# Second attention's pooling: scores from a 32-row or a 128-row product

### What does this kernel compute?

```python
def _L1_cond_ref(hidden, W1, b1, v, prompt_type_ids):
    attn_in = jnp.tanh(jnp.einsum('bsd,da->bsa', hidden, W1) + b1)   # 16 x 128 x 32
    scores = jnp.einsum('bsa,a->bs', attn_in, v)
    ...
    masked_scores = jnp.where(mask, scores[:, None, :], NEG_INF)
    p = jax.nn.softmax(masked_scores, axis=-1)
    pooled = jnp.einsum('bjl,bld->bjd', p, hidden) / cnt[..., None]
    return pooled
...
x = x + _L1_attn_ref(_L1_cond_ref(x, ...), Wq, Wk, Wv, Wg, Wo, gn_weight)   # 4 heads of 32, retention
```

### Which lines change?

The scores as a product of all 128 rows.

The tile `th` and the weights `vb` have 128 partitions in place of 32. `vb` has zeros in the last 96, and so is 64 KB of load in place of 16 KB. VectorE sets `th` to zero once, in `prepare`, in the course of the first layer's expert stage; tanh goes on writing its first 32 partitions, and its first call waits for the zeros. The product in `scores` has the same text and now covers 128 rows. Nothing is reordered.

```diff
-        self.th = sb("th", [A1, 2, P])
+        self.th = sb("th", [P, 2, P])
...
     def tanh(self, act, t):
         ge(act, self.d_u, t + 1)
         ge(act, self.d_sc, t - 1)
-        act.activation(self.th[:, t % 2, :], self.bank[5][0:A1, 0:P], ACT.Tanh, bias=self.nb1[:, 0:1], scale=-1.0).then_inc(self.d_th, 1)
+        if t == 0:
+            act.wait_ge(self.d_still, 1)
+        act.activation(self.th[0:A1, t % 2, :], self.bank[5][0:A1, 0:P], ACT.Tanh, bias=self.nb1[:, 0:1], scale=-1.0).then_inc(self.d_th, 1)
...
     def prepare(self, dve):
+        dve.memset(self.th[:, :, :], 0.0).then_inc(self.d_still, 1)
         self.load.wait(dve, "retention")
...
-        load.add("pooling", "vb", [A1, P])
+        load.add("pooling", "vb", [P, P])
...
-        "w1a": i["L1_cond_W1"], "vb": np.repeat(i["L1_cond_v"][:, None], P, 1), "b1a": i["L1_cond_b1"][:, None],
+        "w1a": i["L1_cond_W1"], "vb": np.repeat(np.pad(i["L1_cond_v"], (0, P - A1))[:, None], P, 1), "b1a": i["L1_cond_b1"][:, None],
```

More of the change, by code:

```diff
@@ L94, in __init__ @@
         (self.d_nb, self.d_u, self.d_th, self.d_sc, self.d_nm, self.d_e, self.d_r, self.d_pn, self.d_tp, self.d_pt, self.d_zp,
-         self.d_z) = (sem(n) for n in (
-             "d_nb", "d_u", "d_th", "d_sc", "d_nm", "d_e", "d_r", "d_pn", "d_tp", "d_pt", "d_zp", "d_z"))
+         self.d_z, self.d_still) = (sem(n) for n in (
+             "d_nb", "d_u", "d_th", "d_sc", "d_nm", "d_e", "d_r", "d_pn", "d_tp", "d_pt", "d_zp", "d_z", "d_still"))
         self.e_wo, self.e_st, self.e_sd, self.e_gp = (sem(n) for n in ("e_wo", "e_st", "e_sd", "e_gp"))
```

### Where does the old version spend its time?

How to read it: one execution, slowest core, us unless ns; L and a number is a source line. 1 busy time by engine, 2 the same in 40 slices (tenths; PEclk the granted TensorE clock), 3 DMA queues, 4 the chain that set the end, 5 groups by cost and what they waited for, 6 DMA issues and landing times.

```text
span 409.4 us, 10885 instructions
## 1 busy us (share of the span) xinstructions
PE 382.2 (93%) x3699; PEld 299.4 (73%) x3699; DVE 240.9 (59%) x1045; ACT 179.9 (44%) x565; POOL 146.3 (36%) x347
## 2 busy tenths in 40 slices
PE   5989999999999898999999989989999999999796
PEld 2544556556566588999999987868868877777695
DVE  3276787788788652222234636785456666676444
ACT  1336666567566551233252533111244555554453
POOL 1247878778778450000001051030023333333210
PEclk8699999999999899999999999999999999999999
DMA  8230000000076112433444320000000000000002
GB/s 271 74 112 10 14 8 9 15 10 10 15 241 223 43 41 85 150 129 123 140 155 154 83 75 2 0 2 0 2 2 1 2 2 1 3 2 0 2 26 79
DMA packets 18743, 23.69 MB, mean 58 GB/s; under 512 B 3042, under 2 KB 10370, under 8 KB 18690
## 3 DMA queue, kind: packets, MB, share of 16 engines
q1 hardware_dynamic: 17538, 21.83, 16.8%
q10 hardware_dynamic: 1152, 1.18, 0.9%
HBM read 21.96 MB, written 1.05 MB: 56 GB/s over the span
## 4 chain that ended last, share of the span: by engine, by line
PE 64%; issue 15%; DVE 9%; POOL 7%; ACT 3%; DMA 1%; POOLq 1%; SPq 0%; DVEq 0%; ACTq 0%
PE ps L559 14%; PE ps L456 8%; PE ps L439 7%; PE ps L566 7%; PE ps L628 6%; DVE nsh L919 5%; POOL rs L1250 4%; PE ps L1312 3%; POOL qk L1243 2%; PE ps L546 2%; PE ps L538 2%; PE ps L613 2%; DMA kt<-in_kt 1%; PE ps L432 1%; DVE nmh L919 1%
## 5 line engine op out<-in xcount | busy, mean ns | idle before, releaser
L919 DVE CUSTOM_DVE_ANT_0 nsh<-causal,ps 128x128 f32<-128x128 f32 x256 | 55.9, 283 | 13.6 <-PE ps L439 12.2
L972 DVE TENSOR_TENSOR hid<-gel,ps 128x512 f32<-128x512 f32 x32 | 22.0, 687 | 57.1 <-ACT gel L814 55.8
L814 ACT ACTIVATE gel<-ps 128x512 f32<-128x512 f32 x32 | 19.1, 597 | 61.3 <-PE ps L559 61.2
L756 ACT ACTIVATE pth<-ps 128x512 f32<-128x512 f32 x64 | 34.6, 596 | 20.5 <-PE ps L444 20.5
L374 POOL TENSOR_SCALAR_AFFINE_SELECT pth<-pth 128x512 f32<-128x512 f32 x64 | 39.3, 641 | 10.8 <-ACT pth L756 10.7
L439 PE MATMUL ps<-kbd,qkr 32*128 32x512 f32 x128 | 36.1, 639 | 2.6 <-DVE nmh L919 1.4
L1243 POOL TENSOR_TENSOR qk<-rtm 128x256 f32<-128x256 f32 x16 | 11.6, 728 | 66.4 <-DVE rtm L1513 66.4
L559 PE MATMUL ps<-xx,swi 128*128 128x128 f32 x256 | 31.7, 277 | 1.5 <-DVE hid L972 1.5
L628 PE MATMUL ps<-we,sc 128*128 128x128 f32 x256 | 32.8, 281 | 0.0
L559 PE MATMUL ps<-xx,ewi 128*128 128x128 f32 x256 | 31.8, 277 | 0.8 <-issue 0.7
L444 PE MATMUL ps<-qbd,qkr 32*128 32x512 f32 x128 | 32.1, 610 | 0.0
(11 more groups left out here) (187 smaller groups left out, 872.4 us busy)
## 6 DMA issues: line engine op xcount, KB each, us to landing
ewi<-in_ewi SPq DMA_DIRECT2D x32, 256.0 KB, 2.8
ewo<-in_ewo SPq DMA_DIRECT2D x16, 256.0 KB, 3.4
mk<-in_masks SPq DMA_DIRECT2D x16, 64.5 KB, 1.9
vs<-in_v SPq DMA_DIRECT2D x16, 64.0 KB, 1.8
out_dram<-fin SPq DMA_DIRECT2D x8, 128.0 KB, 1.8
xx<-in_xt SPq DMA_DIRECT2D x1, 768.0 KB, 8.1
kt<-in_kt SPq DMA_DIRECT2D x1, 768.0 KB, 9.6
wsub<-in_wsub SPq DMA_DIRECT2D x1, 516.0 KB, 4.8
```

Source lines behind the costliest of these rows:

```text
L756: act.activation(pth[:, m % 2, HQ * g:HQ * (g + 1), :], turned_bank(m, g).rearrange("p (j q) -> p j q", j=HQ), ACT.Exp, scale=-1.0).then_i ...
L919: ins = dve.tensor_tensor_reduce(nsh[:, g % 2, j, :], causal[:, :], bank[3 + g % 2][:, j * P:(j + 1) * P], 1.0, -3 * NEG, ALU.add, ALU.min ...
L972: dve.tensor_tensor(hid[:, t % 2, w, :], gel[:, w, :], room[2 * w + 1], ALU.mult).then_inc(b_hid[w], 1)
```

### How fast was the old version?

| | |
|---|---|
| time, median of 3 runs | 411.26 us (408.45 to 412.66) |
| the profiled execution | 411.26 us, its span 409.4 us |
| TensorE / VectorE / ScalarE / GpSimd busy | 93% / 59% / 44% / 36% |
| TensorE busy from 310 to 370 us | 99.6%, granted clock 1.00 |
| `scores`, weight load and pass (32 passes) | 182 and 321 ns, median |
| one turn of the second attention's loop (L1282 to L1282) | 314.48 to 319.76 us: 5.28 us |
| eight passes of 128 rows (L1338) to the next product (L1343) | 315.87 to 316.77 us |
| one turn of the mixture's loop without `scores` | 277.99 to 280.86 us: 2.87 us |
| one with `scores` ahead of it | 283.82 to 286.69 us: 2.87 us |

### What was expected?

The prediction took a ring through projection, VectorE and retained values to bound the second attention's loop (5.28 us a turn), TensorE the mixture's. Loop 0, mixture 0.4 us, filling and load 0: 411.26 + 0.4, about 411.6 us, range 409.6 to 413.4 us.

### Faster or slower?

The edit cost 0.51% of the run time.

The changed kernel took 412.90 us (median of 13 runs, 411.28 to 414.72), the kernel before 410.81 us (13 runs, 408.45 to 412.84): ratio 1.0051, 95% interval 1.0030 to 1.0071, or 1.2 to 2.9 us slower.

A forecast was written before the change was run, and what follows sets the result against it.

The forecast's parts named there:

- the step on the loop: Second attention's loop: the heads' scores aren't needed until VectorE has done three other operations, so 0.05 us a batch counts 0.
- the 0.4 us foretold: Whole kernel: the only time the forecast added to 411.26 us, all of it from the mixture's loop.
- the sum: Whole kernel: 411.26 + 0.4, about 411.6 us, with the second attention's loop, the filling and the load each counted as 0.
- the wider scores add 0.05 us: Second attention's loop, from the projection to the turn of the result: 0.05 us more a batch, 0.7 us over fourteen.
- The terms under it: Pooling's scores: two passes of 128 rows take about 0.22 us; the change to 32-row products only moves behind the scores.
- the faster side: Second attention's loop: scores end some 0.1 us earlier, masking follows closely; 1.4 us less, 409.9 us; over 1% faster 0.05.
- the mixture's loop pays up to 0.4 us: Mixture's loop, where TensorE is the limit: two batches pay up to 0.22 us each, 0.4 us in all.
- the filling and the load cost 0: Ahead of the scores: the filling with zeros and 48 KB more of load lie far ahead of their use, 0.
- TensorE has slack in the loop: Second attention's loop: a ring through VectorE sets the 5.28 us turn; TensorE has 0.26 us without a load, so some slack.
- the outcome foretold for a loop with no slack: Second attention's loop: all sixteen scores paid in full at 0.22 us, 3.5 us, 414.8 us; over 1% slower 0.06.

### Why the time fell within the range and the step on the loop failed

The main cause: in the second attention's loop VectorE's masking waits for the last of the four heads' scores, and this wait lies on the ring that sets the turn (projection, VectorE's masking and gated values, retained values, projection). The wider product of the pooling's scores delays it by 0.13 us, so a turn takes 5.417 us in place of 5.287 us. Twelve such turns (12 x 0.13) make 1.6 us of the 2.1 us measured (412.90 against 410.81 us, ratio 1.0051, interval 1.0030 to 1.0071). With the same wide product, but head 0's product put first and the masking released by it alone, the turn was 5.29 us again and the kernel took 410.66 us (ratio 0.9987, 0.9961 to 1.0014).

- That the time stays within 1% at about 411.6 us, in a range of 409.6 to 413.4 us, with no change that can be told: 412.90 us lies in the range, but the 0.4 us foretold became 2.1 us, and a change can be told, as the interval leaves out 1. The range was wide enough for a loss that the sum had put at nothing, so the hit on the time doesn't bear out the mechanism.
- That the wider scores add 0.05 us between the projection and the turn of the result, 1.27 us in all: the profile after shows 1.25 us, 0.02 us more than before. The 0.05 us was too high because the turn without scores (1.05 us), from which it was worked out, has 0.234 us from the projection's last pass to the first of 32 rows, and the turn with scores 0.205 us. The terms under it held: two passes of 128 rows take 0.22 us, and the change from 128-row to 32-row products takes 0.205 us from start to start with the scores in either kernel (a 128-row pass follows another after 0.112 us), as it only moved behind the scores. The Trainium skill, "TensorEngine Tiling (Array Packing)", Key Properties, says that a change of tiling mode drains TensorE and that different tiles can run in parallel; this trace agrees with both, by those 0.205 us and by heads' passes that start 0.007 us apart.
- That the heads' scores aren't needed until VectorE has done three other operations, so that their delay counts 0: this is the step that failed. Behind the projection VectorE adds the result to x, makes the gate zg, does the masking and then the decayed scores sd, which are what reads the heads' scores. But masking, counted among the three that don't need them, reads the bank into which one head's product writes, and so its code waits for all four heads' scores of the same turn. Before the change it began 0.12 us after the last increment (1.433 and 1.314 us after the projection's start), and so it did after it (1.561 and 1.441 us): the delay came through whole. I saw the 0.12 us between zg and masking in the trace before and took it for the operation's own start. There zg ended at 1.320 us and the last increment came at 1.314 us, so the trace before did not tell the two apart, and what I had counted as slack was none.
- That the scores might end 0.1 us earlier and masking follow them closely, the reason for the faster side: their increment came 0.19 us earlier (0.90 in place of 1.09 us after the projection's start), but masking waited for the heads' scores and came 0.13 us later.
- The delay was also larger than what the products' order adds (0.05 us foretold, 0.02 us measured). Before, three heads ran beside the pooling's scores, and their increments were out of the way when the fourth came at 1.314 us after the projection. After, all four end together and the increments follow one another at 0.042 us, the last at 1.441 us. With one increment in place of four the last came at 1.364 us and the wide kernel's turn was 5.337 us, so 0.08 us of the 0.13 us goes with the three further increments. Of the other 0.05 us the later start of the last pass is 0.02 us (1.050 against 1.030 us), and 0.03 us stays unexplained. The Trainium skill, "TensorE: Matmul & The Clock Gate", section "The cost: per-tile semaphore tail", says that such increments are serialised, and that a single increment on the last tile in place of one on each saves some 26 ns for every tile but one. This trace agrees: three increments fewer brought the last 77 ns forward, 26 ns each, although the increments stand 42 ns apart.
- That the mixture's loop pays up to 0.4 us: over-sized (and the sum of 411.26 us and twice 0.22 us is 411.7 us, not 411.6 us). With 128 rows for its two batches alone the ratio was 1.0000 (0.9973 to 1.0027), and the trace shows 0.1 us, all of it in the second batch's turn (2.96 in place of 2.87 us). In the first batch's turn the mixture's next two groups of products (L617 and L626) take 0.55 us behind the scores' 0.22 us, and the three together, partly beside one another, had taken 0.78 us before: the same.
- That the filling and the load cost 0: with both kept and the product back at 32 rows the kernel took 411.12 us (1.0011, 0.9989 to 1.0033).
- That TensorE has slack in the loop: true, but little. One more 128-row product a turn, 0.22 us, placed where VectorE doesn't wait for it, made the turn 5.446 us and the time 412.96 us, so the slack is 0.06 us a turn and not the 0.26 us without a load ahead of the retained values' weights (L1265) that suggested it. The wider scores' 0.02 us fits into it, so the outcome foretold for a loop with no slack, all sixteen scores paid in full at 3.5 us, didn't come.

What stays open: 1.6 us from the loop and 0.1 us from the mixture leave 0.4 us of the median's 2.1 us, less than its interval of 1.2 to 2.9 us is wide. The one profiled execution after the change (414.72 us, 1.8 us above its median) also sat idle for 2.0 us more ahead of the experts' products (2.7 against 0.7 us):

```profile
198.52 2.02 PE L563 MATMUL ps<-xx,ewi 128*128 128x128 f32 x16 [0.86 <-issue]
...
222.59 2.02 PE L563 MATMUL ps<-xx,ewi 128*128 128x128 f32 x16 [1.06 <-issue]
```

In one profile each of four kernels with the same loads this idle time was 0.5 to 1.8 us and the second attention began at 294.5 to 295.9 us (298.0 us after the change, 296.1 us before); a kernel with the loads of before, and one increment for the four heads, had 1.7 us. So it differs from execution to execution, and nothing here shows that the change brings it; its cause was not looked for.

### What carries over to other kernels?

Before an addition is booked as slack, count for each wait behind it which turn's increment it needs: a guard for a shared bank can wait for a result that seems to be wanted only later. Products of 32 rows that run side by side are worth keeping beside one another, and when several end together and the next engine needs them all, one increment on the last released it 0.08 us sooner than one on each (where the last ended apart from the others, it gained nothing). A loop whose TensorE looks full can be set by a ring through VectorE: the same work under another wait tells which it is, and one product more off the ring tells how much slack there is.

### What was not expected of the hardware?

- Increments of products that end together come one by one: 1.314, 1.356, 1.399 and 1.441 us after the projection's start, 0.042 us apart. The same counter raised once by four came at 1.364 us, later than the first and earlier than the last of them, so that three increments fewer gained 0.077 us and not three times 0.042 us.
- The idle time ahead of a weight load says little of TensorE's slack: 0.26 us stood ahead of the load of the retained values' weights (L1265) before the change, and 0.20 us with one more 128-row product a turn, when TensorE itself was the limit. Only the difference, 0.06 us, had been slack.
